# Routed experts: replies added in DRAM by the indirect DMA, two sum rows per token in place of four reply rows

## What was changed

`expert_replies` shrinks from a row for each pair to two rows for each token (plus rows for slots that hold no token). They are filled with zeros by one more DMA during layer 1's cross attention. The reply store becomes an addition in DRAM (`compute_op=ALU.add`): tiles of even number add into a token's first row, tiles of odd number into its second. From the third tile on, each addition waits until the one two tiles earlier has landed. The final gathers bring two rows a token in place of four, and VectorE's first addition of each batch row goes.

```diff
-    put("reply", np.arange(T)[:, None] * K1 + (np.arange(4)[:, None] * T * K1 + np.arange(K1)[None, :]).reshape(1, -1))
+    put("reply", 2 * (np.arange(T)[:, None] + np.repeat(np.arange(4) * T, K1)[None, :]))
-    put("limit", TOKENS * K1 + np.arange(P)[:, None] + P * np.arange(TILES)[None, :])
+    put("limit", 2 * (TOKENS + np.arange(P)[:, None]) + np.arange(TILES)[None, :] % 2)
...
-            G["replies"] = nc.dram_tensor("expert_replies", [TOKENS * K1 + P * TILES, D], F32).ap()
+            G["replies"] = nc.dram_tensor("expert_replies", [2 * (TOKENS + P), D], F32).ap()
...
         act.dma_start(self.G["slots"][E1 * REGION:E1 * REGION + P, :], self.G["empty"][:, :]).then_inc(self.G["emptied"], 16)
+        sums = self.G["replies"][:, :].rearrange("(i p) d -> p i d", p=P)
+        act.dma_start(sums, bc(self.G["empty"][:, 0:D], 1, 2 * (TOKENS + P) // P)).then_inc(self.G["emptied"], 16)
...
-                    pool.wait_ge(self.G["emptied"], 16 * (E1 + 1))
+                    pool.wait_ge(self.G["emptied"], 16 * (E1 + 2))
...
-        groups = rows[:].rearrange("p (g k) d -> p g (k d)", k=K)[0:T, :, 0:K * D]
+        groups = rows[:].rearrange("p (g k) d -> p g (k d)", k=K)[0:T, :, 0:2 * D]
...
                 sp.dma_start(groups[:, g, :],
-                             replies[b * T * K:(b + 1) * T * K, :].rearrange("(t k) d -> t (k d)", k=K)).then_inc(gathered[g], 16)
+                             replies[2 * b * T:2 * (b + 1) * T, :].rearrange("(t k) d -> t (k d)", k=2)).then_inc(gathered[g], 16)
...
             for j in range(TILES):
                 pool.wait_ge(reply_ready, j + 1)
+                if j >= 2:
+                    pool.wait_ge(replied[(j - 2) % R], 16 * ((j - 2) // R + 1))
                 pool.indirect_dma_start(replies[:, :], bass.IndirectOffsetOnAxis(reply_of[:, j:j + 1], 0),
-                                        rows[:, R + j % R, 0:D], None).then_inc(replied[j % R], 16)
+                                        rows[:, R + j % R, 0:D], None, compute_op=ALU.add).then_inc(replied[j % R], 16)
...
-                nc.vector.tensor_tensor(reply_of[:, j:j + 1], rows[:, j % R, D:D + 1], part("limit")[:, j:j + 1],
-                                        ALU.min).then_inc(reply_listed, 1)
+                if j % 2 == 0:
+                    ins = nc.vector.tensor_tensor(reply_of[:, j:j + 1], rows[:, j % R, D:D + 1], part("limit")[:, j:j + 1], ALU.min)
+                else:
+                    ins = nc.vector.scalar_tensor_tensor(reply_of[:, j:j + 1], rows[:, j % R, D:D + 1], 1.0,
+                                                         part("limit")[:, j:j + 1], ALU.add, ALU.min)
+                ins.then_inc(reply_listed, 1)
...
-                chain.link(nc.vector.tensor_tensor(groups[:, g, 0:2 * D], groups[:, g, 0:2 * D], groups[:, g, 2 * D:4 * D], ALU.add))
                 chain.link(nc.vector.tensor_tensor(X[0:T, b, :], X[0:T, b, :], groups[:, g, 0:D], ALU.add))
                 nc.vector.tensor_tensor(X[0:T, b, :], X[0:T, b, :], groups[:, g, D:2 * D], ALU.add).then_inc(added, 1)
```

More of the change, by code:

```diff
@@ L2442, in dve @@
             to = self.room(b)
-            nc.vector.tensor_scalar(to[:, :, D], self.part("reply", T)[:, 0:K], float(b * T * K), None, ALU.add)
+            nc.vector.tensor_scalar(to[:, :, D], self.part("reply", T)[:, 0:K], float(2 * b * T), None, ALU.add)
             nc.vector.tensor_reduce(to[:, :, D + 1], self.match[0:T, b % Q, :, :], AX_X, ALU.add).then_inc(self.tagged, 1)
@@ L3237, in reply_rows @@
                 b = there.SENT + 2 * h
-                nc.vector.tensor_scalar(to[:, :, D], part("reply", T)[:, 0:2 * K], float(b * T * K), None, ALU.add)
+                nc.vector.tensor_scalar(to[:, :, D], part("reply", T)[:, 0:2 * K], float(2 * b * T), None, ALU.add)
                 return i, to[:, :, D + 1]
```

## The computation

```python
x2 = _layernorm(src, ln2_g, ln2_b)
sel = jax.nn.sigmoid(x2 @ sel_w)
scores, idx = jax.lax.top_k(sel, K)                       # K = 4, E = 32
gate = (jax.nn.one_hot(idx, E, dtype=sel.dtype) * scores[..., None]).sum(-2)
h = jax.nn.relu(jnp.einsum('bsd,edh->bseh', x2, keys))
moe_out = jnp.einsum('bseh,ehd,bse->bsd', h, values, gate)
return src + moe_out
```

## Where the time went without the edit

| what | value |
| --- | --- |
| time, median of 3 runs | 3249.73 us (3249.33 to 3250.61) |
| the profiled execution: its own time, its span | 3246.15 us, 3244.2 us |
| reply stores issued (143) | 2947.3 to 3181.6 us |
| first gather of replies issued | 3184.07 us |
| share of the span, whole kernel: PE, DVE, ACT, POOL | 87%, 72%, 52%, 30% |

### Profiler output for the unedited kernel

How to read it: one execution, slowest core, us unless ns; L and a number is a source line. 1 busy time by engine, 2 the same in 40 slices (tenths; PEclk the granted TensorE clock), 3 DMA queues, 4 the chain that set the end, 5 groups by cost and what they waited for, 6 DMA issues and landing times. The chain is left out here.

```text
span 3244.2 us, 76386 instructions
## 1 busy us (share of the span) xinstructions
PE 2833.7 (87%) x28240; PEld 2039.0 (63%) x28240; DVE 2333.2 (72%) x5011; ACT 1673.2 (52%) x3314; POOL 958.4 (30%) x1223
## 2 busy tenths in 40 slices
PE   7998999999999996749997999999987999946881
PEld 6886566666666664537885666666655777734661
DVE  5998567777777775558886677767755989965667
ACT  4776555655555563324552344444445778732441
POOL 0000344554554554430001000000001244445551
PEclk9999999999999998879998899999988999968996
DMA  7920444554455542460001333333315777755557
GB/s 176 310 71 4 129 139 142 161 160 138 137 162 161 151 144 87 133 183 22 0 0 28 68 71 71 71 68 71 71 30 157 215 218 229 232 176 149 159 158 252
DMA packets 364791, 413.74 MB, mean 128 GB/s; under 512 B 108017, under 2 KB 330513, under 8 KB 364369
## 3 DMA queue, kind: packets, MB, share of 16 engines
q1 hardware_dynamic: 218176, 220.63, 25.4%
q10 hardware_dynamic: 127216, 139.94, 14.6%
q0 software_dynamic: 19104, 49.22, 4.6%
HBM read 125.33 MB, written 252.45 MB: 116 GB/s over the span
## 5 line engine op out<-in xcount | busy, mean ns | idle before, releaser
L2194 DVE TENSOR_REDUCE x_top<-x_scores 112x2 f32<-112x750 f32 x256 | 228.3, 933 | 82.1 <-PE x_scores L2036 79.7
L814 POOL TENSOR_TENSOR x_rstd<-x_var,g_minus_half 112x1 f32<-112x1 f32 x128 | 74.6, 583 | 714.9 <-DVE x_var L810 714.3
L1369 ACT ACTIVATE x_probs<-x_held,x_minus_top 112x488 f32<-112x488 f32 x256 | 177.7, 698 | 173.6 <-DVE x_minus_top L1425 173.6
L1242 POOL TENSOR_TENSOR x_probs<-x_probs,x_inverse 112x488 f32<-112x488 f32 x256 | 250.4, 998 | 10.2
L1283 PE MATMUL x_ring<-w_xkv,x_kv 128*122 128x512 f32 x512 | 236.3, 594 | 0.0
L1276 PE MATMUL x_ring<-x_kv,w_xkv 128*128 128x488 f32 x512 | 233.2, 588 | 1.1 <-ACT x_kv L1345 1.1
L932 ACT ACTIVATE x_v<-x_ring 122x512 f32<-122x512 f32 (+1 forms) x224 | 113.1, 505 | 182.9 <-PE x_ring L1283 152.0
L1419 DVE SCALAR_TENSOR_TENSOR x_held<-x_scores,x_keep 112x976 f32<-112x976 f32 x128 | 150.4, 1175 | 74.4 <-PE x_scores L1296 52.0
L2141 ACT ACTIVATE x_probsT<-x_scores 125x1792 f32<-125x1792 f32 x96 | 159.7, 1664 | 83.3 <-PE x_scores L2056 83.3
L814 POOL TENSOR_TENSOR a_rstd<-a_var,g_minus_half 112x1 f32<-112x1 f32 x64 | 35.5, 555 | 537.8 <-DVE a_var L810 537.8
L3108 POOL DMA_INDIRECT expert_replies<-m_rows,m_reply_of x143 | 139.8, 978 | 105.2 <-ACT m_rows L3200 69.7
(11 more groups left out here) (484 smaller groups left out, 7554.3 us busy)
## 6 DMA issues: line engine op xcount, KB each, us to landing
expert_slots<-d_empty ACTq DMA_DIRECT2D x32, 3612.0 KB, 16.7
by_position<-r_by_position SPq DMA_DIRECT2D x64, 784.0 KB
first_slots<-d_empty SPq DMA_DIRECT2D x8, 3612.0 KB, 32.3
r_bias<-by_position SPq DMA_DIRECT2D x64, 392.0 KB
m_rows<-expert_slots SPq DMA_DIRECT2D x143, 129.0 KB
x_kq_swapped<-x_kq_raw ACTq DMA_DIRECT2D x64, 243.5 KB, 3.6
x_slots<-x_kq SPq DMA_DIRECT2D x512, 30.4 KB
m_rows<-expert_replies SPq DMA_DIRECT2D x32, 448.0 KB, 7.6
```

Source lines behind the costliest of these rows:

```text
L1242: self.nc.gpsimd.tensor_tensor(probs, probs, self.inverse[0:T, u:u + 1].to_broadcast([T, XK]), ALU.mult).then_inc(self.weighted, 1)
L1369: nc.scalar.activation(self.probs[u % 6][0:T, :], self.held[m % 2][0:T, i, :], ACT.Exp, scale=self.scale, bias=self.minus_top[0:T, m % 2, ...
L2194: nc.vector.tensor_reduce(self.top[0:T, g, 2 * half:2 * half + 2], self.scores[0:T, at:at + 1024].rearrange("t (a c) -> t a c", c=512)[:, ...
```

## Timing with the edit

Run time went up by 2.3%.

The changed kernel takes 3326.73 us (median of 8 runs) against 3251.67 us of the kernel before (8 runs): ratio 1.0226, 95% interval 1.021 to 1.0241. It is slower by some 75 us, where 23 were forecast.

A forecast was written before the change was run, and what follows sets the result against it. The prediction took the loop to be bound by a chain of waits, with no engine full, and the tail by DMA engines 94% busy. Loop +43 us and tail -20 us gave +23 us: 3273 us, between 3226 and 3350.

The forecast's parts named there:

- the sign: Whole kernel: slower by 23 us, with chance 0.59 for slower, 0.32 for faster and 0.09 for within 0.2%.
- The tail: From first gather to end, 60 us: about 50 go by bytes and become 30, a gain of about 20 us.
- A tile can't be shorter than half of the way from an issue over its landing to the next issue: Tile loop: store j waits until store j-2 has landed, so half the way bounds a tile, forecast at 1.95 us.
- The size of the round trip: Tile loop: 3.9 us for two tiles, from 2.4 for a plain store, 1.3 more and 0.2 of wake-up.
- The wake-up: Tile loop: 0.2 us added after an addition's landing, within the 3.9 us for two tiles.
- the same sum: Tile loop: 1.95 us a tile, 0.3 us more over 142 tiles, 43 us more.
- The 1.3 us more than a plain store's 2.4: Tile loop: extra time for an addition reading its row from DRAM and sharing engines with loads of tiles.
- the side remark that a wait on plain stores would hide: Tile loop: half of a plain store's 2.4 us, with a wake-up, is 1.35 us a tile and would hide.
- the case named as the strongest one for the other side: Loop and tail: additions land within 3.1 us, the wait never binds at 1.65 us a tile, 3230 us; faster had 0.32.
- The zero fill of 7.4 MB: During cross attention: should cost nothing beside the 32 such fills already there.

## Looking back

### Why the prediction had the sign and not the size

Main cause: each addition waits for the landing of the one two tiles before, and one round trip, from an addition's issue over its landing to the issue that waited for it, takes about 4.7 us. That makes 2.35 us a tile over 143 tiles in place of 1.65 and costs 99.1 us; the smaller gathers and the dropped VectorE addition give 23.3 back.

| kernel | time | loop, us a tile | loop against before |
| --- | --- | --- | --- |
| before | 3251.67 us | 1.65 | |
| changed | 3326.73 us | 2.35 | +99.1 us |
| additions alone | 3304.77 us | 1.87 | +31.8 us |
| wait on two tiles back alone, plain stores | 3287.25 us | 1.85 | +28.1 us |
| additions and wait on two back, old gather | 3374.64 us | 2.38 | +103.4 us |
| additions and wait on three back, old gather | 3315.02 us | 1.92 | +38.5 us |
| additions and wait on one back, old gather | 3679.03 us | 4.55 | +411.9 us |
| smaller gather alone, half of the replies left out of the sum | 3232.46 us | 1.67 | +2.8 us |

(The kernel before took 3251.67 us beside the changed one, and 3261 us beside the others.)

- The tail, forecast to shrink by about 20 us because its DMA time goes by bytes: right in size. It went from 60.1 to 36.8 us, and to 36.1 with the smaller gather alone. The DMA engines were full in both kernels (share 1.00 from 3196 to 3240 us before, 1.02 from 3287 to 3316 us after, at 348 and 350 GB/s). But VectorE was nearly as full: it was busy for 41.58 of those 44 us before the change and never idle for over 0.15 us after 3196 us, and each gather landed just before its first addition. So the bytes bring their 20 us only because VectorE's first addition, 22.1 us in all, went with them. With fewer bytes and all three additions the tail would take some 57 us: 49.3 of additions, 2.9 to the first landing and 4.6 after the last addition. That is an estimate from the two traces; no run has the one without the other.
- A tile can't be shorter than half of the way from an issue over its landing to the next issue: right. With the distance of one, two and three tiles the loop took 4.55, 2.38 and 1.92 us a tile.
- The size of the round trip is the step that failed. It was put at 3.9 us for two tiles: 3.7 to the landing and 0.2 of wake-up. The landing was nearly right: 3.74 us in the quiet end of the loop, and 3.87 on average over all 143 additions. The wake-up was not. Where the loop drains, GpSimd started the next addition 0.73 us after the landing, and the next plain store after 0.75; over the whole loop it was 0.82 us on average from a landing to the issue that waited for it, as 32 of the 141 also stood behind the addition just before them. At 4.7 us the same sum gives (2.35 - 1.65) x 142 = 99 us in place of 43. Of the missing 56 us, 0.62 us more of wake-up are 44 and 0.17 us more to the landing are 12. The 1.3 us more than a plain store's 2.4 were put down to the read in DRAM and to the loads of tiles; the addition showed them on a quiet queue too, 3.74 against 2.41, so they belong to the addition, and the loads added little. Whether they are the read itself or the smaller packets of an addition (128 of 1 KB in place of 32 of 4 KB) stays open.
- The same slip was in the side remark that a wait on plain stores would hide, at 1.35 us a tile (with the 0.2 us of wake-up of the main sum it would be 1.3). Alone it took 1.85 us a tile. The 2.4 us to the landing had been read at the quiet end of the loop, and over the whole loop the round trip of a plain store was 3.70 us on average, 0.54 more than in the drain.
- The addition's price on GpSimd was not in the sum. An issue occupies it for 1.55 us in place of 0.96, with 0.30 before the next: 1.86 us a tile, over the 1.65 of the loop. With the additions and no wait at all the kernel took 3304.77 us. So the case named as the strongest one for the other side, the wait hidden and 3230 us reached, could not happen: even with a free wait the loop would lose 31.8 us, more than the tail's 23.3.
- The profile names ScalarE for most of GpSimd's idle time after the change (107.6 us). It is not the cause: at the loop's end 11 additions were issued after ScalarE's last reply, and over the loop a reply was written 23.4 us before its addition in the median. One landing released both engines, and ScalarE started first.
- The zero fill of 7.4 MB cost nothing that shows: the loop started at 2946.4 us, before at 2947.3. The kernels that fill 14.7 MB started it at 2962 to 2974 us, two that fill nothing at 2953.4 and 2956.2; the reason stays open.

### What to carry to other kernels

Here a wait on a DMA's landing gave each tile the whole round trip divided by the distance of the wait, wherever that was over the loop's own pace: take the time to landing from inside the loop, not from a quiet end, and add what the issuing engine needs from landing to issue, here 0.7 us. Here the distance of three took the wait nearly out of the loop (1.92 us a tile against 1.87 without it). Price an instruction of another kind on its issuing engine as well: GpSimd had 1.26 us of issue in a tile of 1.65, and with additions it had 1.86 and set the pace. And before taking bytes out of a stretch with full DMA engines, look whether a compute engine is as full beside them: here a smaller gather alone, with VectorE's three additions kept, would have left some 57 of the tail's 60.1 us by the estimate above.

### What the runs showed of the hardware

- An indirect DMA that adds in DRAM, 128 rows of 1 KB, occupied GpSimd for 1.55 us against 0.96 for the same store without the addition; the next issue came 0.30 us later in both.
- It landed 3.74 us after its issue on a quiet queue, the plain one 2.41 us. The Trainium skill, in "DMA: Bandwidth & Descriptors", section Anatomy of one DMA, gives for a DMA that GpSimd issues a fixed 2.0 us plus bytes over 436 GB/s; by that the plain store of 131 KB would take 2.3 us, which is an estimate from the page, and the trace agrees with its 2.41.
- It takes more of the DMA engines. The software queue's share rose from 4.6% of 3244.2 us to 7.9% of 3320.5, that is 113 us for 143 additions or 0.79 us of all 16 engines each, and its packets from 19,104 to 32,832, 96 more an addition. Without the wait the engines were 89% busy in the loop (0.89 x 1.87 = 1.66 us a tile, before 0.54 x 1.65 = 0.89). The Trainium skill says in "Collectives: The Full Stack", section The bandwidth ceiling, of the reduce primitive of a collective that it reads two sources for each write. No run here shows such a second read: the software queue moved 49.22 MB with additions and without, and the profile counts 125.33 MB read from HBM for the kernel before as for the kernel with additions alone. What the added packets are, the trace shows: in the loop a plain store went out as 32 packets of 4 KB, an addition as 128 packets of 1 KB, one for each row. Such a packet took 182 ns on average before and 143 ns in the changed kernel.
- From a landing to the next indirect DMA on GpSimd it was 0.73 to 0.76 us where nothing else held it; ScalarE started about 0.1 us after a landing.
